# Softmax attention: who makes the fp16 high and low parts of the values

**Trace summary.** How to read it: one execution, slowest core, us unless ns; L and a number is a source line. 1 busy time by engine, 2 the same in 40 slices (tenths; PEclk the granted TensorE clock), 3 DMA queues, 4 the chain that set the end, 5 groups by cost and what they waited for, 6 DMA issues and landing times. The chain is left out here.

```text
span 3385.2 us, 68827 instructions
## 1 busy us (share of the span) xinstructions
PE 2398.5 (71%) x17707; PEld 1913.9 (57%) x17708; DVE 2425.6 (72%) x8477; ACT 1789.0 (53%) x4634; POOL 1620.4 (48%) x1655
## 2 busy tenths in 40 slices
PE   2219994663329992007768999999999999998776
PEld 2218883553318782005546777777777777776455
DVE  3327885664328884338977888888888888887797
ACT  2104442222114441004537888888888888887453
POOL 3554555653654555655642443443444444343564
PEclk9999997875559996558999999999999999999899
DMA  4112221112111223110000000000000000000000
GB/s 144 38 56 60 64 66 54 42 37 94 41 58 58 65 68 101 44 34 0 0 25 4 5 4 4 4 4 4 4 4 4 7 4 4 4 4 1 10 19 22
DMA packets 120313, 106.73 MB, mean 32 GB/s; under 512 B 14324, under 2 KB 106036, under 8 KB 119652
## 3 DMA queue, kind: packets, MB, share of 16 engines
q1 hardware_dynamic: 103780, 71.63, 6.7%
q0 software_dynamic: 16384, 33.59, 3.3%
HBM read 58.99 MB, written 41.98 MB: 30 GB/s over the span
## 5 line engine op out<-in xcount | busy, mean ns | idle before, releaser
L1959 POOL TENSOR_TENSOR p_prob<-p_prob,p_inverse 128x512 f32<-128x512 f32 x512 | 532.2, 1040 | 823.7 <-DVE p_inverse L1779 823.7
L1877 ACT ACTIVATE p_prob<-p_neg,p_neg_max 128x256 f32<-128x256 f32 x1024 | 508.4, 502 | 2.3 <-DVE p_neg_max L1773 2.0
L1773 DVE CUSTOM_DVE_ANT_0 p_neg<-p_s_ps,top_bias 128x256 f32<-128x256 f32 x1024 | 394.1, 421 | 145.9 <-PE p_s_ps L1987 119.1
L853 ACT ACTIVATE p_e_hT<-p_e_h_ps,p_b 128x256 f32<-128x256 f32 x576 | 226.0, 474 | 293.7 <-PE p_e_h_ps L806 293.6
L1883 ACT ACTIVATE p_probT<-p_t_ps 128x512 f16<-128x512 f32 x512 | 305.2, 596 | 139.2 <-PE p_t_ps L2025 137.6
L686 POOL DMA_INDIRECT rows_by_expert<-p_r_z,p_r_target x256 | 250.8, 980 | 238.9 <-DVE p_r_target L549 161.8
L1783 DVE SCALAR_TENSOR_TENSOR p_probT<-p_t_ps,p_probT 128x512 f16<-128x512 f32 x512 | 351.1, 686 | 2.3 <-ACT p_probT L1883 2.3
L816 PE MATMUL p_e_o_ps<-p_w,p_e_hT 128*128 x2304 | 292.9, 280 | 38.5 <-ACT p_e_hT L853 37.1
L2025 PE MATMUL p_t_ps<-top_ident,p_prob 128*128 128x128 f32 x2048 | 307.3, 273 | 1.8 <-POOL p_prob L1959 1.8
L816 PEld LDWEIGHTS p_e_o_ps<-p_w,p_e_hT 128*128 128x128 f32 x2304 | 267.9, 191 | 64.1 <-issue 60.7
L994 POOL DMA_INDIRECT p_got<-results_by_block,p_source x256 | 247.2, 966 | 114.2 <-issue 78.3
(11 more groups left out here) (254 smaller groups left out, 6539.5 us busy)
## 6 DMA issues: line engine op xcount, KB each, us to landing
p_e_z<-rows_by_expert SPq DMA_DIRECT2D x144, 128.0 KB, 2.1
results_by_block<-p_e_result SPq DMA_DIRECT2D x72, 256.0 KB, 2.4
p_r_w<-in_w SPq DMA_DIRECT2D x2, 2048.0 KB, 7.8
p_w<-in_w SPq DMA_DIRECT2D x2, 2048.0 KB, 11.8
rows_by_expert<-p_r_z,p_r_target POOLq DMA_INDIRECT x256
p_got<-results_by_block,p_source POOLq DMA_INDIRECT x256
p_reversed<-bias_by_distance SPq DMA_DIRECT2D x2, 2048.0 KB
p_keyT<-p_zT SPq DMA_DIRECT2D x16, 256.0 KB, 2.7
```

Of the source, the lines that this page charges most:

```text
L1773: ins = v.tensor_tensor_reduce(neg[k % 2][:, t, :], s_ps[k % 2][:, t, :], bias[:, t, h, :], -1.0 / SCORE_SCALE, HUGE, ALU.add, ALU.min, ne ...
L1877: ins = act.activation(prob[k % PROBS][:, t, :], neg[k % 2][:, t, :], ACT.Exp, bias=neg_max[k % 2][:, t:t + 1], scale=-1.0, accum_out=tota ...
L1959: pool.tensor_tensor(prob[k % PROBS][:], prob[k % PROBS][:], inverse[k % PROBS][:].unsqueeze(2).to_broadcast([P, SEQ_TILES, SEQ]), ALU.mult)\
```

**Old kernel.**

| what | value |
|---|---|
| median of three runs | 3383.65 us (3383.56 to 3384.86) |
| the profiled execution | 3386.97 us, span 3385.2 us |
| busy over the span | TensorE 71%, VectorE 72%, ScalarE 53%, GpSimd 48% |
| busy in one group of the softmax attention (2282.40 to 2364.80 us, 82.40 us) | TensorE 78.34, VectorE 70.23, ScalarE 70.20, GpSimd 32.91 us |
| granted TensorE clock in that group | 1.00 of full speed |

**Reference program.**

```python
def bias_attention_reference(hidden_states, w_q, w_k, w_v, w_o, rel_bias_table):   # hidden: 32 x 256 x 128
    q = shape(hidden_states @ w_q)        # 16 heads of 64
    k = shape(hidden_states @ w_k)
    v = shape(hidden_states @ w_v)
    scores = jnp.einsum('bhqd,bhkd->bhqk', q, k) + compute_bias(rel_bias_table, S, S)
    attn = jax.nn.softmax(scores, axis=-1)
    ctx = jnp.einsum('bhqk,bhkd->bhqd', attn, v)
    return jnp.transpose(ctx, (0, 2, 1, 3)).reshape(B, S, INNER) @ w_o

x = x + 0.5 * moe(layernorm(x))
x = x + decay_attention(layernorm(x))
x = x + 0.5 * moe(layernorm(x))
x = x + 0.5 * fp4_ffn(layernorm(x))
x = x + bias_attention_reference(layernorm(x), ...)      # the stage of the change
x = x + 0.5 * fp4_ffn(layernorm(x))
```

**Patch.** ScalarE copies the projected values from PSUM once, whole and scaled, as fp32 into one of two SBUF tiles, after which the PSUM bank is free again. GpSimd makes the fp16 high part from that tile by a copy and the low part by a subtraction, between its multiplications by the inverse. VectorE no longer makes the low part. TensorE's projection waits for the whole copy, its output product for the low part; ScalarE waits for GpSimd before it writes one of the two tiles again.

```diff
@@ -1632,6 +1632,7 @@
         keyT = m.sb("keyT", [P, 2, GN], F16)
         gT = [m.sb(f"gT{b}", [P, 2, QUAD, GN], F16) for b in range(2)]
         val = [m.sb(f"val{b}", [P, 2, GT, QUAD * D], F16) for b in range(2)]
+        whole = [m.sb(f"whole{b}", [P, QUAD * D]) for b in range(2)]
         neg = [m.sb(f"neg{b}", [P, SEQ_TILES, SEQ]) for b in range(2)]
         neg_max = [m.sb(f"neg_max{b}", [P, SEQ_TILES]) for b in range(2)]
         prob = [m.sb(f"prob{b}", [P, SEQ_TILES, SEQ]) for b in range(PROBS)]
@@ -1649,7 +1650,8 @@
 
         loaded, link = m.sem("loaded"), m.sem("link")
         stats_ready, z_ready, act_done, act_taken = m.sem("stats_ready"), m.sem("z_ready"), m.sem("act_done"), m.sem("act_taken")
-        v_done, v_high, v_taken = m.sem("v_done"), m.sem("v_high"), m.sem("v_taken")
+        v_done, v_whole, v_high, v_low = m.sem("v_done"), m.sem("v_whole"), m.sem("v_high"), m.sem("v_low")
+        split_begun = m.sem("split_begun")
         s_done, max_ready, prob_ready = m.sem("s_done"), m.sem("max_ready"), m.sem("prob_ready")
         turned, probT_high, probT_low = m.sem("turned"), m.sem("probT_high"), m.sem("probT_low")
         exp_ready, inverse_ready = m.sem("exp_ready"), m.sem("inverse_ready")
@@ -1782,11 +1784,6 @@
                 v.wait_ge(probT_high, i * GROUP_UNITS + (k + 1))
                 v.scalar_tensor_tensor(probT[k % 2][:, 1, :, :], t_ps[k % 2][:], PROB_SCALE, probT[k % 2][:, 0, :, :],
                                        ALU.mult, ALU.subtract).then_inc(probT_low, 1)
-
-            def keep_low_v(i, g, n):
-                v.wait_ge(v_high, v_number(i, g, n) + 1)
-                v.scalar_tensor_tensor(val[g % 2][:, 1, n, :], v_ps[:], VALUE_SCALE / (Z_SCALE * B_SCALE), val[g % 2][:, 0, n, :],
-                                       ALU.mult, ALU.subtract).then_inc(v_taken, 1)
 
             def keep_low_z(i):
                 v.wait_ge(high_ready, g_number(i, 0))
@@ -1820,9 +1817,6 @@
                         keep_low_probT(*before)
                     if j - 1 in G_SLOTS and has_next:
                         keep_low_g(*follows(i, g), G_SLOTS.index(j - 1))
-                    slot = v_slot_behind(i, k, first, ahead)
-                    if slot:
-                        keep_low_v(*slot)
                     if k == 0 and not first:
                         add_output(i - 1, 0)
                     if k == 4 and not first:
@@ -1847,7 +1841,6 @@
             keep_low_z(0)
             for n in range(QUAD):
                 keep_low_g(0, 0, n)
-                keep_low_v(0, 0, n)
             for k in range(3):
                 biased_max(0, k)
             invert(0, 0)
@@ -1891,9 +1884,12 @@
                 act.activation(gT[g % 2][:, 0, n, :], act_ps[:], ACT.Copy, scale=G_SCALE / (Z_SCALE * A_SCALE))\
                     .then_inc(high_ready, 1)
 
-            def take_high_v(i, g, n):
-                act.wait_ge(v_done, v_number(i, g, n) + 1)
-                act.activation(val[g % 2][:, 0, n, :], v_ps[:], ACT.Copy, scale=VALUE_SCALE / (Z_SCALE * B_SCALE)).then_inc(v_high, 1)
+            def take_v(i, g, n):
+                number = v_number(i, g, n)
+                act.wait_ge(v_done, number + 1)
+                if not (isinstance(number, int) and number < 2):
+                    act.wait_ge(v_low, number - 1)
+                act.activation(whole[n % 2][:], v_ps[:], ACT.Copy, scale=VALUE_SCALE / (Z_SCALE * B_SCALE)).then_inc(v_whole, 1)
 
             def keep_output(i, b):
                 act.wait_ge(o_done[b], i + 1)
@@ -1915,7 +1911,7 @@
                         take_high_g((g + 1) % QUADS, n, g_use(i, g, n))
                     slot = v_slot_behind(i, k, first, ahead)
                     if slot:
-                        take_high_v(*slot)
+                        take_v(*slot)
                     if k == 2 and not first:
                         keep_output(i - 1, 1)
                     if k == GROUP_UNITS - 2:
@@ -1941,7 +1937,7 @@
             take_high_z(0)
             for n in range(QUAD):
                 take_high_g(0, n, 1 + n)
-                take_high_v(0, 0, n)
+                take_v(0, 0, n)
             exponent(0, 0)
             exponent(0, 1)
             body(0, True, True)
@@ -1960,15 +1956,28 @@
                                    inverse[k % PROBS][:].unsqueeze(2).to_broadcast([P, SEQ_TILES, SEQ]), ALU.mult)\
                     .then_inc(prob_ready, 1)
 
-            def body(i, ahead):
+            def split_v(i, g, n):
+                number = v_number(i, g, n)
+                pool.wait_ge(v_whole, number + 1)
+                pool.sem_inc(split_begun, 1)
+                pool.tensor_copy(val[g % 2][:, 0, n, :], whole[n % 2][:]).then_inc(v_high, 1)
+                pool.wait_ge(v_high, number + 1)
+                pool.tensor_tensor(val[g % 2][:, 1, n, :], whole[n % 2][:], val[g % 2][:, 0, n, :], ALU.subtract).then_inc(v_low, 1)
+
+            def body(i, first, ahead):
                 for k in range(GROUP_UNITS):
                     if k + 1 < GROUP_UNITS or ahead:
                         normalise(*unit_behind(i, k, 1))
-
+                    slot = v_slot_behind(i, k, first, ahead)
+                    if slot:
+                        split_v(*slot)
+
+            for n in range(QUAD):
+                split_v(0, 0, n)
             normalise(0, 0)
-            body(0, True)
-            loop_groups(pool, 1, GROUPS - 1, lambda i: body(i, True))
-            body(GROUPS - 1, False)
+            body(0, True, True)
+            loop_groups(pool, 1, GROUPS - 1, lambda i: body(i, False, True))
+            body(GROUPS - 1, False, False)
 
         @block.tensor
         def _(pe):
@@ -1994,7 +2003,7 @@
             def project_v(i, g, n):
                 number = v_number(i, g, n)
                 if not (isinstance(number, int) and number == 0):
-                    pe.wait_ge(v_taken, number)
+                    pe.wait_ge(v_whole, number)
                 toks, heads = slice(n * P, (n + 1) * P), slice(g * QUAD, (g + 1) * QUAD)
                 three_passes(v_ps[:], (zT[:, 0, toks], zT[:, 1, toks]),
                              (b_high[:, heads, :].rearrange("p h d -> p (h d)"), b_low[:, heads, :].rearrange("p h d -> p (h d)")))\
@@ -2029,7 +2038,7 @@
                 g, b, hd = quad_of(k), k % UNITS // QUAD, k % QUAD
                 first, last = g == 0 and hd == 0, g == QUADS - 1 and hd == QUAD - 1
                 if hd == 0:
-                    pe.wait_ge(v_taken, v_number(i, g, b * SEQ_TILES + SEQ_TILES - 1) + 1)
+                    pe.wait_ge(v_low, v_number(i, g, b * SEQ_TILES + SEQ_TILES - 1) + 1)
                 if first and not first_group(i):
                     pe.wait_ge(o_added[b], i)
                 pe.wait_ge(probT_low, i * GROUP_UNITS + (k + 1))
```

**After the run.** The kernel needs nearly the same time, 0.23% more.

The changed kernel takes 3392.07 us against 3383.86 us of the kernel before (medians of 22 runs each), a ratio of 1.0023 with a 95% interval of 1.0017 to 1.003. VectorE was relieved, GpSimd's instructions were as short as hoped, and the kernel lost 8 us all the same.

A forecast was written before the change was run, and what follows sets the result against it. TensorE was taken to bound the softmax attention, with 60 us of stalls put down to VectorE. Two thirds of these, 40 us, were counted as gained, giving 3343 us, in a range of 3318 to 3384 us.

The forecast's parts named there:

- TensorE is the bound, but stalls for about 60 us put down to VectorE: Softmax attention: TensorE bounds it but waits 38.9 us in 860 us for VectorE, scaled to 60 us over the stage.
- Two thirds of the stalls come back, 40 us: Softmax attention: 174 us less VectorE work recovers 40 of TensorE's 60 us of waits; the rest is chain length.
- the last of a quad's four low parts of the values shortly ahead of the longest wait: Softmax attention: the quad's last removed VectorE instruction (681 ns) stands shortly before the low part TensorE awaits longest.
- GpSimd's work was counted as GpSimd's time alone: GpSimd, every second unit: copy 0.75 us, subtraction 1.45 us, two multiplications of 1.04 us, 4.3 us in 5.15 us, off the path.
- The way to the slower side that I named: GpSimd's subtraction takes 2.29 us, two units 5.5 us; GpSimd bounds the stage at 1408 us, kernel about 3474 us; slower overall: 0.16.

**Why the prediction was wrong.**

**The outcome and its cause.** The change makes the kernel 8.2 us slower (ratio 1.0023) because short VectorE instructions, the statistics of the next group's layer norm, are held until GpSimd's new copy or subtraction beside them ends: 0.95 us at the variance, 0.13 and 0.85 us in a Newton step, 1.93 us in each group, in the stretch where TensorE waits for VectorE. A group has 16 splits, each a copy and a subtraction by GpSimd. With only the 2 that hold these instructions cut to 8 of 512 columns, the kernel ran 20.5 us faster than before; with the 14 others cut and these two kept, it stayed 6.4 us slower. The two effects nearly cancel: VectorE's relief from the values' low part is worth 21.4 us (measured with all splits of the loop cut), the holds 15 x 1.93 = 29 us, and 29 - 21.4 = 7.6 us is what was lost.

**"TensorE is the bound, but stalls for about 60 us put down to VectorE" was right.** In 25 of a group's 32 units TensorE keeps its pace of 2.39 to 2.41 us in both kernels; time is won or lost only in the few units in which it waits.

**"Two thirds of the stalls come back, 40 us" was mis-sized; without the holds the term measures 21.4 us.** I priced VectorE's relief as if VectorE were late everywhere. In most units it had time to spare: it waited 73.0 us in 860 us for the scores in before and 157.6 us in after, so most of the freed time became idle time. With all splits cut, TensorE's waits for VectorE in 860 us fell from 38.9 to 25.3 us: about a third came back, not two thirds. A stall with no backlog of VectorE behind it did not react. Before one such wait, VectorE of the kernel before runs so (timeline of VectorE):

```profile
2296.28 0.42 DVE L1773 CUSTOM_DVE_ANT_0 p_neg<-p_s_ps,top_bias 128x256 f32<-128x256 f32 x1 [0.34 <-PE p_s_ps L1987]
...
2296.97 0.69 DVE L1783 SCALAR_TENSOR_TENSOR p_probT<-p_t_ps,p_probT 128x512 f16<-128x512 f32 x1
2297.57 0.68 DVE L1799 SCALAR_TENSOR_TENSOR p_gT<-p_act_ps,p_gT 128x512 f16<-128x512 f32 x1
```

VectorE waits for scores first, and from there the two maxima, the probabilities' low part and the queries' low part follow without a gap; the values' low part, which the change removes, isn't among them. TensorE waits 0.37 us for that end in before and in after. Only beside the statistics is VectorE busy without a break for several units; there the two removed instructions gave 0.60 and 0.59 us of the 1.35 us that a group gains. I also had the last of a quad's four low parts of the values shortly ahead of the longest wait; in the trace of before it is the third, 2.8 us ahead of the queries' low part, and the last stands behind it.

**The step that failed outright: GpSimd's work was counted as GpSimd's time alone.** Its size was estimated well: copy 0.61 us (0.75 said), subtraction 1.16 us (at most 1.45 said), and the multiplications stayed off the path. But a four-element VectorE instruction of 0.17 us took 1.12 us beside the subtraction and ended 0.02 us behind it. The Trainium skill says in GPSIMD Engine Reference, section 8 "Key points", that GpSimd shares its SBUF interfaces with VectorE and contends with VectorE instructions that have two SBUF inputs or run in a two-port mode. The trace agrees as far as the two-input instructions go: the SBUF-only products and steps were held (0.16 to 1.01 us), those with one operand in PSUM weren't (686 ns before and after). Of the instructions with a single SBUF input, the variance's was held (0.17 to 1.12 us), while the reciprocals and the aggregations that started beside a copy or a subtraction weren't (at most 0.17 us). That the held one was in such a mode is not shown by any run here.

**The way to the slower side that I named did not happen.** I feared a subtraction of 2.29 us that would make GpSimd the bound. GpSimd kept idling 196.7 us in 860 us for VectorE's inverse.

**What to carry to other kernels.**

Before work is moved to GpSimd, list the VectorE instructions that will run beside it and read all their operands from SBUF. Here all those with two such operands that started beside GpSimd's copy or subtraction lasted until it ended, however small they were, and one form of three with a single one did. Beside GpSimd's multiplication no statistics instruction started, so whether it holds them is not shown. A hold matters only where VectorE has a backlog that another engine waits for. Relief of an engine is worth what it shortens in the stretches where that engine is busy without a break, not its busy time over the stage: here 256 instructions of 0.681 us, 174 us, taken away were worth 21.4 us.

**What the runs showed of the hardware that was not expected.**

- The hold lasts to the end of the GpSimd instruction: VectorE instructions of 0.15 to 0.17 us took 0.28 to 1.12 us and ended 0.02 us behind it, behind a copy with one input as well as behind a subtraction. Reciprocals and aggregations of the same length, which read one operand, ran beside the same GpSimd instructions in at most 0.17 us. Reading the statistics into and out of PSUM, or moving them to units without a split, wasn't tried.
- When GpSimd's copy and subtraction ran beside the unrelieved VectorE, TensorE paused 2.29 us once a group, and towards the end of the pause the granted clock fell to the lower of its two levels (1.2 GHz; 0.62 as the mean of a stretch of 4.5 us). It was 0.50 still from 2288.50 to 2288.75 us and 1.00 from 2288.80 us on; the loss was 1.53 us. In the changed kernel the longest such pause is 1.90 us, and its unit is followed by one of 2.40 us at a granted clock of 1.00.
